# A transformer layer on one core: causal mask on VectorE for all query tiles, high halves of the hidden rows on ScalarE, one hand-over moved

**Trace summary.** The page is one execution under the profiler, slowest core; times in us unless marked ns, Lnnn a source line. Parts: engine busy times, 40 slices in busy tenths (PEclk is TensorE's granted clock), DMA queues, the critical chain, the costliest instruction groups (busy, mean ns, idle before and its releaser), DMA issues. The chain is left out here.

```text
span 2657.7 us, 50466 instructions
## 1 busy us (share of the span) xinstructions
PE 2570.9 (97%) x19070; PEld 1394.5 (52%) x19070; DVE 1914.1 (72%) x4279; ACT 1403.1 (53%) x2355; POOL 666.6 (25%) x1310
## 2 busy tenths in 40 slices
PE   8769999999999999999999999999999999999999
PEld 5634555545555555555555555554555555455555
DVE  4677868777685877768677786867768687776862
ACT  5374654637455473645547365563736546274551
POOL 2232221313222131322313122131322213132220
PEclk9569999999999999999999999999999999999999
DMA  5313131131313113131321313122131311313110
GB/s 178 92 45 76 45 76 42 43 80 34 92 33 87 34 45 84 37 86 35 74 51 45 84 37 84 37 63 62 41 80 45 76 45 46 76 33 91 25 41 17
DMA packets 310915, 159.56 MB, mean 60 GB/s; under 512 B 188304, under 2 KB 280464, under 8 KB 310160
## 3 DMA queue, kind: packets, MB, share of 16 engines
q1 hardware_dynamic: 308544, 155.28, 24.8%
q10 hardware_dynamic: 2128, 1.06, 0.2%
HBM read 46.69 MB, written 16.78 MB: 24 GB/s over the span
## 5 line engine op out<-in xcount | busy, mean ns | idle before, releaser
L689 ACT ACTIVATE probs<-trans,small 128x512 f32<-128x512 f32 (+1 forms) x704 | 518.3, 738 | 324.7 <-PE trans L815 310.1
L942 PE MATMUL dense<-w_hi,g_all 128*128 128x512 f16 x2048 | 643.4, 379 | 0.0
L1144 DVE TENSOR_TENSOR pt_lo<-probs,pt_hi 128x512 f16<-128x512 f32 (+1 forms) x704 | 468.7, 666 | 230.3 <-PE value L1024 182.7
L531 POOL TENSOR_SCALAR_AFFINE_SELECT probs<-probs 128x128 f32<-128x128 f32 (+2 forms) x704 | 302.9, 431 | 1024.3 <-ACT probs L689 1022.5
L924 PE MATMUL dense<-h_all,w_hi 128*128 128x512 f16 x1800 | 535.2, 379 | 0.0
L619 ACT ACTIVATE pt_hi<-probs 128x512 f16<-128x512 f32 (+1 forms) x704 | 409.2, 581 | 43.3 <-POOL probs L531 43.2
L679 ACT ACTIVATE probs<-dense,b,small 128x512 f32<-128x512 f32 x225 | 174.8, 777 | 444.1 <-PE dense L924 443.9
L942 PE MATMUL dense<-w_lo,g_all 128*128 128x512 f16 x1024 | 387.8, 379 | 0.0
L1281 DVE CUSTOM_DVE_ANT_0 score<-score,mask_wide 128x512 f32<-128x512 f32 (+1 forms) x512 | 317.7, 631 | 40.2 <-PE score L994 37.8
L924 PE MATMUL dense<-h_all,w_lo 128*128 128x512 f16 x900 | 340.8, 379 | 0.0
L942 PEld LDWEIGHTS dense<-w_hi,g_all 128*128 128x128 f16 x2048 | 196.2, 97 | 195.8
(11 more groups left out here) (190 smaller groups left out, 3909.2 us busy)
## 6 DMA issues: line engine op xcount, KB each, us to landing
stacks<-g_all SPq DMA_DIRECT2D x360, 128.0 KB, 2.4
xn<-in_x SPq DMA_DIRECT2D x64, 256.0 KB, 2.9
out<-att SPq DMA_DIRECT2D x64, 256.0 KB, 2.2
base<-in_x SPq DMA_DIRECT2D x60, 256.0 KB, 2.9
g_all<-in_L_cond_W SPq DMA_DIRECT2D x4, 2048.0 KB, 10.6
stacks<-w_hi SPq DMA_DIRECT2D x24, 128.0 KB, 2.4
stacks<-max_rows SPq DMA_DIRECT2D x128, 4.0 KB, 1.9
h_all<-row_parts SPq DMA_TRANSPOSE x96, 3.1
```

The lines of the kernel that those rows point to most:

```text
L531: pool.affine_select(out=own, in_=own, compare_op=ALU.is_ge, fill=0.0, base=0, pattern=[[0, heads], [1, P]], channel_multiplier=-1).then_i ...
L689: act.activation(probs[:, g % 3, 0:width], trans_ps[g % 2][:, 0:width], ACT.Exp, bias=log_p, scale=exp_scale).then_inc(exp_done, 1)
L942: mm = pe.matmul(ff_bank(t)[:], gsrc[:, j, t * P:(t + 1) * P], wsrc[:, j], start=(n == 0), stop=(n == F_MMS - 1))
L1144: dve.tensor_tensor(pt_lo[:, g % 2, 0:width], probs[:, g % 3, 0:width], pt_hi[:, g % 3, 0:width], ALU.subtract).then_inc(p_low, 1)
```

**Old kernel.**

| quantity | value |
|---|---|
| time, median of 3 runs | 2659.62 us |
| profiled execution: its own time / its span | 2659.43 us / 2657.7 us |
| TensorE matmul busy | 2570.9 us (97%) |
| VectorE busy | 1914.1 us (72%) |
| ScalarE busy | 1403.1 us (53%) |
| ScalarE idle before the Gelu of `feed_1` (L679), ended by TensorE | 443.9 us |
| VectorE, high halves in `feed_1` (L1231), 240 of them | 481 ns each |
| GpSimd busy | 666.6 us (25%) |
| mean granted TensorE clock | 0.98 of full speed |

**Reference program.**

```python
h = layernorm(x, gamma1, beta1)
Q, K, V = (heads(h @ W + b) for W, b in ((Wq, bq), (Wk, bk), (Wv, bv)))
scores = einsum('bhqd,bhkd->bhqk', Q, K) / sqrt(32)
attn = softmax(where(causal, scores, -inf))
x1 = x + merge(attn @ V) @ Wo + bo
h2 = layernorm(x1, gamma2, beta2)
ff = gelu(h2 @ W1 + b1) @ W2 + b2
out = x + gate * (x1 + ff - x)
```

**Patch.** VectorE's masked maximum is used for every head of every group, so the mask matmuls and their bf16 identity go. In `feed_1` ScalarE makes the high half of the hidden rows right after its Gelu, and VectorE only the low half. The order of uses in the attention steps is moved: group 29 stands at step 6, groups 30 to 43 at steps 8 to 21, GpSimd's split of the fourth tile's maxima at step 23, and the hand-over on TensorE at step 24.

```diff
-COLS, BIASES, LATE, CONSTS = 2, 3, 6, 14
+COLS, BIASES, LATE, CONSTS = 2, 3, 6, 12
...
-STEP_USES = {s: S(24 + s) for s in range(1, 7)}
-STEP_USES.update({s: S(23 + s) for s in range(8, 21)})
-STEP_USES.update({7: [("G", 2)], 22: [("G", 3)]})
+STEP_USES = {s: S(24 + s) for s in range(1, 5)}
+STEP_USES.update({s: S(22 + s) for s in range(8, 22)})
+STEP_USES.update({6: S(29), 7: [("G", 2)], 24: [("G", 3)]})
...
-GUARD_SPLIT = {5: 2, 21: 3}
+GUARD_SPLIT = {5: 2, 23: 3}
...
                     act.activation(probs[:, j % 2], hidden_bank(j)[:], ACT.Gelu, bias=b_1[:, j:j + 1],
                                    scale=inv_s1).then_inc(gelu_done, 1)
+                    act.wait_ge(gelu_done, FJ * f + j + 1)
+                    if j == 0:
+                        act.wait_ge(stacked, 16 * STACK_DMAS * (f + 2))
+                    act.activation(g_hi[:, j], probs[:, j % 2], ACT.Copy, scale=scale[:, 4:5]).then_inc(g_high, 1)
...
-                if heads == 1:
-                    dt, j = divmod(h0, HPT)
-                    pe.matmul(ps[:, 0:width], stacks[0:GUARD_ROW, 0, j, dt, qt * P:(qt + 1) * P],
-                              stacks[0:GUARD_ROW, 1, j, dt, 0:width], start=True, stop=True,
-                              skip_group_check=True).then_inc(scored, 1)
-                    return
                 for a in range(heads):
                     dt, j = divmod(h0 + a, HPT)
-                    pe.matmul(ps[:, a * width:(a + 1) * width],
-                              stacks[0:GUARD_ROW, 0, j, dt, qt * P:(qt + 1) * P],
-                              stacks[0:GUARD_ROW, 1, j, dt, 0:width], start=True, stop=False,
-                              skip_group_check=True)
-
-                    last = pe.matmul(ps[:, a * width + qt * P:(a + 1) * width], ident_b[:], mask,
-                                     start=False, stop=True, skip_group_check=True)
+                    last = pe.matmul(ps[:, a * width:(a + 1) * width],
+                                     stacks[0:GUARD_ROW, 0, j, dt, qt * P:(qt + 1) * P],
+                                     stacks[0:GUARD_ROW, 1, j, dt, 0:width], start=True, stop=True,
+                                     skip_group_check=True)
                 last.then_inc(scored, 1)
...
-            def hidden_parts(f, j):
-                dve.wait_ge(gelu_done, FJ * f + j + 1)
-                if j == 0:
-                    dve.wait_ge(stacked, 16 * STACK_DMAS * (f + 2))
-                dve.tensor_scalar(g_hi[:, j], probs[:, j % 2], scale[:, 4:5], None,
-                                  ALU.mult).then_inc(g_high, 1)
+            def hidden_low(f, j):
                 dve.wait_ge(g_high, FJ * f + j + 1)
...
-                if heads == 1:
-                    row = score_ps[u % 2][:, 0:width]
-                    dve.tensor_tensor_reduce(row, row, mask_wide[:, T - width:T], 1.0, LOWEST, ALU.add, ALU.max,
-                                             rmax[:, qt % 2, j, dt:dt + 1]).then_inc(maxed, 1)
-                    return
-                ps = score_ps[u % 2][:, 0:heads * width].rearrange("p (a k) -> p a k", a=heads)
-                dve.tensor_reduce(rmax[:, qt % 2, j:j + heads, dt], ps, AX_X, ALU.max).then_inc(maxed, 1)
+                for a in range(heads):
+                    dt, j = divmod(h0 + a, HPT)
+                    row = score_ps[u % 2][:, a * width:(a + 1) * width]
+                    last = dve.tensor_tensor_reduce(row, row, mask_wide[:, T - width:T], 1.0, LOWEST, ALU.add, ALU.max,
+                                                    rmax[:, qt % 2, j, dt:dt + 1])
+                last.then_inc(maxed, 1)
```

More of the change, by code:

```diff
@@ L115 @@
            _jobs[sum(QUOTA[:s]):sum(QUOTA[:s + 1])] for s in range(STEPS)]
-assert sum(map(len, FILLERS)) == len(_units) + len(_jobs) and USES.index(("G", 3)) % 2 and max(STEP_USES) <= UNIT_STEP
+assert sum(map(len, FILLERS)) == len(_units) + len(_jobs) and USES.index(("G", 3)) % 2 and max(STEP_USES) < UNIT_STEP + 4
 def step_of(kind, t):
@@ L240, in build @@
         mask = mask_wide[:, T - P:T]
-        ident_b = sb("ident_b", [P, P], BF16)
         ident_h = sb("ident_h", [P, P], F16)
@@ L478, in _ @@
             pool.memset(mask_wide[:], 0.0).then_inc(consts_made, 1)
-            pool.memset(ident_b[:], 0.0).then_inc(consts_made, 1)
             pool.memset(ident_h[:], 0.0).then_inc(consts_made, 1)
@@ L483, in _ @@
             pool.memset(v_all[:, :, :, DH + 1:DH + 2], 0.0).then_inc(consts_made, 1)
-            pool.wait_ge(consts_made, 10)
+            pool.wait_ge(consts_made, 9)
             pool.affine_select(out=ident_h[:], in_=ident_h[:], compare_op=ALU.not_equal, fill=1.0, base=0,
-                               pattern=[[-1, P]], channel_multiplier=1).then_inc(consts_made, 1)
-            pool.affine_select(out=ident_b[:], in_=ident_b[:], compare_op=ALU.not_equal, fill=1.0, base=0,
                                pattern=[[-1, P]], channel_multiplier=1).then_inc(consts_made, 1)
@@ L1241, in feed_1 @@
                     if j > 0:
-                        hidden_parts(f, j - 1)
+                        hidden_low(f, j - 1)
                         z_rows(f + 1, Z_STATS.get(j - 1), Z_NORM.get(j - 1))
```

**After the run.** The kernel now needs 0.81% less time.

The kernel takes 2638.43 us after the change (median of 4 runs, 2637.41 to 2640.18) against 2659.77 us before it (4 runs): 21.3 us less, ratio 0.9919 with a 95% interval of 0.9905 to 0.9933. The time lies inside the forecast range (2616 to 2641) and 11 us above the forecast of 2627. The profiled execution took 2638.0 us with a span of 2636.3 us.

A forecast was written before the change was run, and what follows sets the result against it. TensorE, busy for 97% of the span, was taken to bound the kernel. 2659.6 - 30 (mask matmuls) - 5 (hand-over) gave about 2625 us, set at 2627 for small stalls, range 2616 to 2641.

The forecast's parts named there:

- The mask matmuls, put at 30 us: First feed-forward product, TensorE: removing all 512 mask matmuls at 0.058 us each gains about 30 us, nearly all on the path.
- The masked maxima on VectorE, estimated at 0.28 and 0.40 us: VectorE, first eight hidden tiles: 0.28 us for 128 columns, 0.40 us for 256; an item pays 3.6 us more.
- The stalls: Tiles 1 to 3: VectorE needs up to 3.9 us against TensorE's 3.0 us; at most a few tenths an item.
- The danger named for the other side: Tiles 1 to 5: VectorE falls behind, TensorE stalls over 2 us in each of 16 items; about 2668 us; slower: 0.03.
- the bank wait: Next item's first projection unit waits for its bank as the last score moves one step later: half a microsecond an item.
- ScalarE stands idle 444 us before its Gelu, so it has room: Feed-forward: ScalarE's 444 us idle, against about 0.6 us for each of 240 copies, leaves room for the high halves.
- The copy, put at about 0.6 us: ScalarE, feed-forward: each copy making a high half takes about 0.6 us, 240 copies counted.
- The moved hand-over, put at 5 us net: Attention steps: moving the fourth maxima hand-over one step removes TensorE's 14.4 us GpSimd wait; 5 us net after new bank waits.

**Why the prediction was right in direction and 11 us too low.**

The main cause of the outcome is the 512 mask matmuls that leave TensorE. With them left out of the kernel before, and nothing put in their place, it took 2630.42 us against 2660.42 us: 30.0 us less. The change as a whole gains 21.3 us, because its ScalarE part puts a new wait at the seam between the feed-forward product and attention, 11 us, and its move of the order gains little. The time fell inside the range because the range was wide: it left room for a VectorE that comes late, and what cost the 11 us was ScalarE.

- **The mask matmuls, put at 30 us: right.** The forecast read 0.058 us for one from the distance of starts, not from the 0.22 us of a record. The run without them shows 0.060 us (the feed-forward stretch of an item falls from 48.70 to 46.78 us, 32 of them in it). The Trainium skill ("TensorE: Matmul & The Clock Gate", "Wait — 56ns, not 53.3ns?") gives N / 2.4 GHz + about 2.5 ns from start to start when matmuls follow one another at 2.4 GHz, 55.6 ns for 128 columns. At a granted clock of 1.00 in this stretch (2.4 GHz) this case is close to it: 0.11 us for two in the trace before, 60 ns by the run without them.
- **The masked maxima on VectorE, estimated at 0.28 and 0.40 us: right.** They follow one another every 0.25 and 0.38 us:

```profile
555.89 0.33 DVE L1267 CUSTOM_DVE_ANT_0 score<-score,mask_wide 128x128 f32<-128x128 f32 x1
...
556.14 0.33 DVE L1267 CUSTOM_DVE_ANT_0 score<-score,mask_wide 128x128 f32<-128x128 f32 x1
...
558.66 0.46 DVE L1267 CUSTOM_DVE_ANT_0 score<-score,mask_wide 128x256 f32<-128x256 f32 x1
...
559.04 0.46 DVE L1267 CUSTOM_DVE_ANT_0 score<-score,mask_wide 128x256 f32<-128x256 f32 x1
```

  The stalls came as counted, a few tenths of a microsecond an item: 0.14 us in the kernel after, 0.43 us where VectorE also keeps the high halves (47.21 against 46.78 us). The danger named for the other side, stalls over 2 us an item, did not come: VectorE has next to no gap over the first five hidden tiles (549.3 to 563.0 us of one item) and is nearly in time. Nor do its numbers give the 2668 us that was named for it: 2625 + 16 x 2 is 2657, and the bank wait was in the 2625 already.
- **"ScalarE stands idle 444 us before its Gelu, so it has room": this step failed.** The step set the 444 us of idle time against 240 copies of 0.6 us. But the idle time is a sum over the gaps between Gelus, and 15 of an item's 16 copies do fit into them. The sixteenth has no gap behind it: the next things on ScalarE are the table load (1.28 us) and the first exponentials, and TensorE's third transposed scores need the bank that those free. In the kernel before that chain ended just in time, so the copy's 0.72 us went straight onto TensorE, 1.47 to 2.19 us between two sets of transposed scores. With that one copy of each item back on VectorE and all else as changed, the kernel took 2627.61 us, and the rest of the item fell by 0.74 us, 11 us in all. What the part gives back is small: without the high halves VectorE delays the feed-forward stretch by 0.29 us less an item. As a whole it costs 5 to 7 us: 2643.48 us with it and 2636.58 us without it, both with the masked maxima and the order of before.
- **The copy, put at about 0.6 us: 0.72 us.** A copy of the same size from SBUF (the on-chip memory), without the per-partition scale, takes 0.61 to 0.63 us in this trace. The Trainium skill ("ScalarE: Activation LUTs", "What ACT_TABLE_LOAD costs") says that each per-partition pointer operand adds about 93 ns to an activation; the trace agrees, with about 0.1 us between the two copies.
- **The moved hand-over, put at 5 us net: right in kind and size.** (The two numbers it was made of, 14.4 us less half a microsecond in 16 items, give 6.4.) The wait of TensorE for GpSimd, 14.4 us, went, and the next item's first projection unit now waits 11.2 us in 15 waits for its bank, 0.75 us each where half a microsecond was counted. With the whole order of before put back the kernel took 2643.48 us, by the ratios 4 us more than with the move. Most of what the move could bring is lost because the score groups go one step later with it, and VectorE reads the last one late: with the groups at their old steps and the hand-over at step 24 the kernel took 2628.63 us.

The terms make up the difference to the forecast: 11 us for the last copy, which the forecast left out; the other terms are within 2 to 3 us of their sizes, as far as the runs resolve them. With both waits taken away, the last copy back on VectorE and the score groups at their old steps, the kernel took 2618.65 us.

**What to carry to other kernels.**

An engine's idle time in a stage says that it has room inside the stage, not at its end: before work is given to it, follow the last instance of that work to the first instruction of the next stage, and leave that instance where it was if a chain waits behind it. When a use is moved later to clear one wait, look up what else was moved with it and who takes the buffer next. Price a short matmul by the distance of starts in its own stretch of the timeline.

**What the runs showed of the hardware that was not expected.**

The copy that ScalarE makes behind an item's last Gelu takes 0.72 us and delayed TensorE by 0.72 us, but the wait row shows 0.56 us: idle time is counted from the modelled end of the matmul before (a record of 0.33 us at 598.36, where without the wait the next matmul starts 0.17 us behind such a one, 604.51 to 604.68), so a wait row of TensorE can be about 0.16 us too short for each wait, here 2.4 us in 15. Part of a wait for a bank also shows only in the weight load's rows (0.30 us before a group of score matmuls in the kernel before with the masked maxima alone), with none in those of the matmul. Such a row does not prove a delay: in the kernel before, the weight load of the third transposed scores shows 0.24 us of waiting for ScalarE, while the matmuls start 1.47 us apart, as they do in the kernel with the last copy taken off ScalarE.
